# A gated two-memory recurrence in a Perceiver layer: features and factors in one block, tokens in time order

**Trace summary.** One profiled execution on the slowest core, in us unless ns is written; L12 is line 12 of the kernel. 1 busy time (PEld: TensorE's weight loads), 2 busy tenths in 40 slices (PEclk: granted clock), 3 DMA queues, 4 the chain that ended last, 5 costly groups with the idle time before them and its releaser, 6 DMA issues. The chain is left out here.

```text
span 1562.3 us, 35879 instructions
## 1 busy us (share of the span) xinstructions
PE 1258.3 (81%) x14310; PEld 838.0 (54%) x14310; DVE 1039.6 (67%) x2129; ACT 658.7 (42%) x1301; POOL 326.3 (21%) x404
## 2 busy tenths in 40 slices
PE   3589999999999999985900656678238999999998
PEld 2367777777777777764400233344134666666664
DVE  8456666666666666638499756766665666666665
ACT  3156666666666666660442300111023444444443
POOL 4322222222222222101039223445100000000000
PEclk9799999999999999997955757999568999999999
DMA  4344444344344433202000000000004333333332
GB/s 150 90 138 107 108 107 107 105 107 105 105 106 105 106 105 96 67 14 55 0 0 0 0 0 1 0 1 1 0 23 126 118 118 118 117 118 116 120 117 86
DMA packets 57010, 119.59 MB, mean 77 GB/s; under 512 B 14192, under 2 KB 27760, under 8 KB 56880
## 3 DMA queue, kind: packets, MB, share of 16 engines
q1 hardware_dynamic: 56880, 117.74, 27.3%
HBM read 74.94 MB, written 1.84 MB: 49 GB/s over the span
## 5 line engine op out<-in xcount | busy, mean ns | idle before, releaser
L474 DVE TENSOR_REDUCE mx<-bank 128x1 f32<-128x384 f32 (+1 forms) x512 | 283.0, 569 | 140.4 <-PE bank L601 139.9
L289 POOL TENSOR_TENSOR ctx<-rows_room,ctx 128x384 f16<-128x384 f32 (+1 forms) x128 | 121.0, 950 | 420.2 <-DVE ctx L463 413.2
L601 PE MATMUL bank<-kT,qblk 96*128 96x384 f16 (+1 forms) x512 | 171.4, 337 | 27.2 <-issue 21.4
L624 PE MATMUL bank<-qblk,kT 98*128 98x128 f16 (+1 forms) x1664 | 177.9, 220 | 9.2 <-ACT weights_room L382 6.8
L624 PEld LDWEIGHTS bank<-qblk,kT 98*128 98x128 f16 (+1 forms) x1664 | 125.4, 99 | 60.0 <-ACT qblk L387 9.6
L382 ACT ACTIVATE rows_room<-bank 128x384 f32<-128x384 f32 (+1 forms) x256 | 131.4, 515 | 38.5 <-PE bank L624 38.1
L382 ACT ACTIVATE weights_room<-bank 128x384 f32<-128x384 f32 (+1 forms) x256 | 129.7, 515 | 36.6 <-PE bank L624 35.7
L587 PE MATMUL bank<-wkvh,ctx 128*128 128x256 f16 (+1 forms) x832 | 144.1, 274 | 0.0
L1820 ACT ACTIVATE hidh<-hid 128x512 f16<-128x512 f32 x96 | 60.4, 629 | 197.9 <-DVE hid L1863 197.9
L468 DVE SCALAR_TENSOR_TENSOR kl<-bank,bk_scaled,kh 128x384 f16<-128x384 f32 (+1 forms) x128 | 80.7, 632 | 75.5 <-ACT kh L364 74.8
L581 PE MATMUL bank<-ctx,wkvh 128*128 128x384 f16 (+1 forms) x512 | 110.0, 337 | 9.0 <-POOL ctx L289 8.6
(11 more groups left out here) (296 smaller groups left out, 2301.1 us busy)
## 6 DMA issues: line engine op xcount, KB each, us to landing
rows_room<-in_ctxT_dram SPq DMA_DIRECT2D x32, 800.5 KB, 5.1
kT<-kh SPq DMA_DIRECT2D x256, 100.1 KB, 2.5
cw<-cw_rows SPq DMA_DIRECT2D x192, 128.0 KB, 2.5
kT<-kl SPq DMA_DIRECT2D x128, 100.1 KB, 2.4
wgu<-in_guT_dram SPq DMA_DIRECT2D x48, 256.0 KB, 2.7
wd<-in_downT_dram SPq DMA_DIRECT2D x48, 128.0 KB, 2.6
q_rows<-v SPq DMA_DIRECT2D x48, 32.0 KB, 1.8
ctx<-in_x_dram SPq DMA_DIRECT2D x1, 1024.0 KB, 6.6
```

The lines of the kernel that those rows point to most:

```text
L289: pool.tensor_tensor(ctx_hl[u][1][:, j, c0:c0 + w], raw[:, j, c0:c0 + w], ctx_hl[u][0][:, j, c0:c0 + w], ALU.subtract).then_inc(ctx_low, 1)
L474: dve.tensor_reduce(mx[:, h, p, n:n + 1], score[n % 2][:, 0:COLS[n][1]], AX.X, ALU.max).then_inc(mx_done, 1)
L601: pe.matmul(score[n % 2][:, 0:w], qblk[u][0:STACK, g, :, :].rearrange("p h q -> p (h q)"), kT[u][0:STACK, g, c0:c0 + w], start=True, stop= ...
L624: ins = pe.matmul(keyed[n % 2][0:rows, s * P:(s + 1) * P], kT[u][:, g, m0:m0 + rows], qblk[u][:, g, :, :].rearrange("p h q -> p (h q)"), s ...
```

**Old kernel.**

| what | us |
|---|---|
| median of 3 runs | 1565.47 (1562.04 to 1569.66) |
| profiled execution, its own time | 1564.02 |
| span of the profile | 1562.3 |
| attention and what follows it, to the features' first product on VectorE | 0 to 737.4 |
| `features` and `factors` | 737.4 to 889.3 |
| `scan` | 889.3 to 1116.4 |
| output of the memory, routing, experts | 1116.4 to the end |

**Computes.**

```python
k, v, q = _l2norm(x @ Wk), x @ Wv, _l2norm(x @ Wq)
alpha_fast = jnp.exp(8.0 * sigmoid(x @ Waf + baf) * log(sigmoid(fast_lambda) + 1e-08))   # alpha_slow likewise
importance = sigmoid(gelu(x @ ir_w1 + ir_b1) @ ir_w2 + ir_b2)
path_w = softmax(x @ pw_w + pw_b)                     # three weights for each token
neural_update = gelu(v @ nm_w1 + nm_b1) @ nm_w2 + nm_b2
def step(carry, inp):                                 # fH, sH: [b, d, d]; nS: [b, d]
    pred = (q_t @ fH + q_t @ sH) * 0.5
    surprise = sigmoid(sum((v_t - pred) ** 2))
    fH = af * fH + (1 - af) * surprise * k_t (v_t - k_t @ fH)^T
    sH = as * sH + (1 - as) * (importance > 0.5) * surprise * k_t (v_t - k_t @ sH)^T
    nS = nS + (surprise > 0.7) * (neural_update - nS) * 0.1
    out_t = pw[0] * (q_t @ fH) + pw[1] * (q_t @ sH) + pw[2] * nS
```

**Modification.** Tokens are put in time order (column = step x 16 + batch) when the normed input is turned. `features` and `factors` become one block, `memory_inputs`. Decays between steps are now running products of alpha, not exponentials of differences of sums; u is (alpha - 1) k, so signs turn in the scan. The path softmax is taken with tokens on the partitions (8 x 3 columns) and spread to all partitions by TensorE. GpSimd does nothing in this block, and in the scan only the scaling of z by the block's decay: all masks go to VectorE, the outputs' far part is copied by ScalarE, w is kept for all blocks, and the outputs' part within a half is added by VectorE after the last step. The output stage reads the scan's results through a view that goes back to batch order. The core of the diff:

```diff
-                dve.tensor_copy(t.yT[:, :, n * P:(n + 1) * P],
-                                bank[n][:, 0:DM].rearrange("p (j q) -> p j q", j=CI)).then_inc(moved, 1)
+                dve.tensor_copy(by_time[:, :, 2 * n:2 * n + 2, :],
+                                bank[n][:, 0:DM].rearrange("p (j b t) -> p j b t", j=CI, b=2)).then_inc(moved, 1)
...
-            pool.wait_ge(lg_exped, 1)
-            pool.tensor_tensor(top[:, :], lg[:, 0, :], lg[:, 1, :], ALU.add).then_inc(pool_done, 1)
...
+            def update(x):
+                dve.scalar_tensor_tensor(out=u[:, x, :], in0=al[:, x, :], scalar=-1.0, in1=kq[:, 0, :],
+                                         op0=ALU.add, op1=ALU.mult).then_inc(updates, 1)
+
+            def chains(x):
+                ux, ax, cx, zx = u4[:, x], al4[:, x], chain[:, x], zn4[:, x]
+                done.inc(dve.tensor_tensor(cx[:, :, 0:2 * BATCH], ux[:, :, 0:2 * BATCH], ax[:, :, BATCH:3 * BATCH], ALU.mult))
...
+            def pairs(dst, x, right):
+
+                for d in range(1, HALF):
+                    rows = (HALF - d) * BATCH
+                    i0 = (0, 0, HALF - 1, 2 * HALF - 3)[d] * BATCH
+                    left = (None, u4[:, x, :, 0:rows], chain[:, x, :, 0:rows], chain[:, x, :, 2 * BATCH:])[d]
+                    right_rows = right[..., d * BATCH:HALF * BATCH]
+                    if len(right.shape) == 4:
+                        left = left.unsqueeze(1).broadcast_to([P, 2, GROUPS, rows])
+                    last = done.inc(dve.tensor_tensor(dst[..., i0:i0 + rows], left, right_rows, ALU.mult))
...
+            k = place["paths", 0]
+            dve.wait_ge(pe_done, k + 1)
+            dve.tensor_tensor(lg[:, :, :], bank[k % 8][:, 0:3 * TILES].rearrange("p (n j) -> p n j", j=3),
+                              w.cols[:, 7:10].unsqueeze(1).broadcast_to([P, TILES, 3]), ALU.add).then_inc(took["dve"], 1)
...
-            dve.wait_ge(exped, 1)
-            for i, (s, r) in enumerate(PAIR_S):
-                last = md.inc(dve.tensor_tensor(f.cp[:, :, 0, i, :], f.cp[:, :, 0, i, :], u4[:, :, :, s], ALU.mult))
...
-            pool.wait_ge(exped, 2)
-            for i, (s, r) in enumerate(PAIR_O):
-                last = done.inc(pool.tensor_tensor(f.co[:, :, i, :], f.co[:, :, i, :], u4[:, :, :, s], ALU.mult))
...
 def scan(nc, c, m, f, s, bank):
...
-                    pool.wait_ge(w_ready, BLK * n + t + 1)
-                    last = done.inc(pool.tensor_tensor(
-                        tmpo[:, :, 0:cnt, :], co[:, :, i0:i0 + cnt, :, 2 * n + h],
-                        w[:, :, 0, :, t].unsqueeze(2).broadcast_to([P, 2, cnt, BATCH]), ALU.mult))
...
-                            pool.tensor_tensor(coef(n + 1, *it), raw[i % 2][:, :, :, :], own, ALU.mult).then_inc(x_masked, 1)
...
+                src = ring[q % 2][:, 0:3 * BATCH * width].rearrange("p (j b) -> p j b", b=BATCH)
+                own = (f.row_mask if kind == "cross" else f.half_mask)[:, :].unsqueeze(1).broadcast_to([P, 3 * width, BATCH])
+                dve.tensor_tensor(coef(n, kind, k, x).rearrange("p i t b -> p (i t) b"), src, own, ALU.mult).then_inc(x_out, 1)
...
+            dve.wait_ge(out_read, 2 * NB - 1)
+            out4 = m.out[:, :, :].rearrange("p x (g r) -> p x g r", g=GROUPS)
+            w_half = s.w_rows[:, :, 0, :, :, :].rearrange("p x n (h t) b -> p x (n h) (t b)", t=HALF)
+            for d in range(HALF):
+                rows = (HALF - d) * BATCH
+                i0 = PAIR_O.index((0, d)) * BATCH
+                for x in range(2):
+                    done.inc(dve.tensor_tensor(later_out[:, x, :, 0:rows], f.co[:, x, :, i0:i0 + rows], w_half[:, x, :, 0:rows],
+                                               ALU.mult))
+                dve.wait_ge(dve_done, done.n)
+                for x in range(2):
+                    own = out4[:, x, :, d * BATCH:HALF * BATCH]
+                    done.inc(dve.tensor_tensor(own, own, later_out[:, x, :, 0:rows], ALU.subtract))
+                dve.wait_ge(dve_done, done.n)
```

More of the change, by code:

```diff
@@ L853, in features @@
-        pool_weighted, pool_done = sem("f_pool_weighted"), sem("f_pool_done")
-        block = ctx.enter_context(nc.Block())
[L857 to L863, removed]
+        w_irb, lam8, neg_b = sb("w_irb", [P, P]), sb("lam8", [P, 2]), sb("neg_b", [P, 1])
@@ new lines, in memory_inputs @@
+        cp_ready, co_ready, summed, stored = sem("f_cp_ready"), sem("f_co_ready"), sem("f_summed"), sem("f_stored")
+        block = ctx.enter_context(nc.Block())
+        jobs = ([(n, h, "act") for n in ("af", "as") for h in range(2)]
+                + [("k", 0, "dve"), ("k", 1, "dve"), ("q", 0, "dve")]
+                + [(("norm", 0), h, "dve") for h in range(2)] + [("q", 1, "dve")]
+                + [("ir", h, "act") for h in range(2)] + [(("norm", 1), h, "dve") for h in range(2)]
+                + [("paths", 0, "dve")] + [("imp", h, "dve") for h in range(2)]
+                + [("v", h, "act") for h in range(2)]
+                + [(("spread", j), h, "dve" if j < 2 else "act") for j in range(3) for h in range(2)]
+                + [(("nm1", j), h, "act") for j in range(2) for h in range(2)] + [("nu", h, "act") for h in range(2)])
@@ L895, in _, with half, by_batch, free @@
+        def half(h):
+            return slice(CHUNK * h, CHUNK * h + CHUNK)
+        def by_batch(a, h):
+            return a[:, :].rearrange("p (b t) -> p t b", b=BATCH)[:, STEPS // 2 * h:STEPS // 2 * (h + 1), :]
         @block.tensor
         def _(pe):
-            def wait_for(e, n):
-                pe.wait_ge(took[e], n)
+            def free(k):
+                if k >= 8:
+                    if k - 8 < len(jobs):
+                        e, n = taken[k - 8]
+                        pe.wait_ge(took[e], n)
+                    else:
+                        pe.wait_ge(stored, k - 8 - len(jobs) + 1)
@@ L920, in _ @@
                 else:
                     pe.wait_ge(squared, 2 * name[1] + h + 1)
-                    parts = [(c.ones[:, :], sq[:, name[1], half])]
-                for i, (lhs, rhs) in enumerate(parts):
-                    ins = pe.matmul(b[:, :], lhs, rhs, start=(i == 0), stop=(i == len(parts) - 1))
+                    parts = [(b[:, :], c.ones[:, :], sq[:, name[1], half(h)], True, True)]
+                for out, lhs, rhs, first, last in parts:
+                    ins = pe.matmul(out, lhs, rhs, start=first, stop=last)
@@ L925, in _ @@
                 ins.then_inc(pe_done, 1)
+            for k, (kind, a, cols) in enumerate(chunks):
+                free(len(jobs) + k)
+                if kind == "cp":
+                    pe.wait_ge(cp_ready, 1 + a // cp_half)
+                else:
+                    pe.wait_ge(co_ready, 1 + (a + CHUNK - 1) // co_half)
+                pe.matmul(bank[(len(jobs) + k) % 8][:, :], c.ones[:, :], cols, start=True, stop=True).then_inc(summed, 1)
+        kq, oq, al, u, chain = m.kq, m.oq, m.al, m.u, m.chain
@@ L927, in _, with halves, first, second @@
+        def halves(a):
+            return a.rearrange("p x (g r) -> p x g r", g=GROUPS)
+        al4, u4, oq4, kq4 = halves(al), halves(u), halves(oq), halves(kq)
+        run4, zn4 = halves(held[:, :, :]), halves(f.zn[:, :, :])
+        def first(a):
+            return a[:, :, 0::2, :]
+        def second(a):
+            return a[:, :, 1::2, :]
+        def times(a, lo, hi):
+            return a[:, :, :, lo * BATCH:hi * BATCH]
         @block.scalar
@@ L946, in take, with square, inverse @@
                 ins.then_inc(took["act"], 1)
+            def square(n, h):
+                act.wait_ge(took["dve"], taken[place["kq"[n], h]][1])
+                act.activation(sq[:, n, half(h)], kq[:, n, half(h)], ACT.Square).then_inc(squared, 1)
+            def inverse(n):
+                act.wait_ge(took["dve"], taken[place[("norm", n), 1]][1])
+                act.activation(nrm[:, n, :], nrm[:, n, :], ACT.Ln).then_inc(nrm_log, 1)
+                act.wait_ge(nrm_log, n + 1)
+                act.activation(nrm[:, n, :], nrm[:, n, :], ACT.Exp, scale=-0.5).then_inc(nrm_inverse, 1)
@@ L949, in _ @@
             act.activation(lam8[:, :], w.cols[:, 10:12], ACT.Sigmoid).then_inc(lam_sig, 1)
-            for name, h, e in jobs:
-                if e == "act" and name != "nu":
+            act.wait_ge(lam_eps, 1)
+            act.activation(lam8[:, :], lam8[:, :], ACT.Ln).then_inc(lam_log, 1)
+            for name in ("af", "as"):
+                for h in range(2):
                     take(name, h)
-            act.wait_ge(lam_eps, 1)
-            act.activation(lam8[:, :], lam8[:, :], ACT.Ln).then_inc(logs, 1)
@@ L956, in _ @@
[L956 to L959, removed]
+            act.wait_ge(lam_scaled, 1)
+            act.wait_ge(took["act"], 4)
+            for x in range(2):
+                act.activation(al[:, x, :], al[:, x, :], ACT.Exp, scale=lam8[:, x:x + 1]).then_inc(decays, 1)
@@ L961, in _ @@
+            for h in range(2):
+                square(0, h)
+            square(1, 0)
```

(140 more changed lines are left out.)

464 lines of the change are left out of this document (150 added, 314 removed).

**Predicted.** VectorE was taken to bound the kernel between layer-norm and scan. 1565 - 80 (before the scan) - 15 (scan) + 12 (output sums) + 3 (strided reads, copies) = 1485, set to 1483 us for overlap; range 1464 to 1500.

**Effect.** New time over old: 0.9438, so faster.

The kernel after takes 1480.01 us (median of 4 runs, 1473.85 to 1482.15), beside 1567.42 us (median of 4) for the kernel before: a ratio of 0.9438, 95% interval 0.9415 to 0.9461. The profiled execution's span is 1476.2 us.

A forecast was written before the change was run, and what follows sets the result against it.

The forecast's parts named there:

- the overlap taken off: Whole sum: the new schedule's overlap may be a little better than the VectorE list, so 1483 us instead of 1485.
- What bound the old stretch: Layer-norm before the memory to the scan: VectorE binds, busy nearly throughout 152 us; TensorE has some 66 us of products.
- Contention in the factors: Before the scan: with GpSimd multiplying too, a VectorE multiply of 512 columns takes 2388 ns, as long as 2000 alone.
- The block's list and its waits: New block before the scan: VectorE work about 51 us, waits 8 and 6, end about 9; some 72 us in all.
- The first decays and keys: New block before the scan: VectorE waits 8 us for them.
- the norms: New block before the scan: 6 us of waiting for the two inverse norms.
- The scan: Scan steps: without GpSimd's output product beside residual updates, and with contiguous batches, about 25 us of VectorE go; 15 counted.
- the 10 us taken off: Scan: 15 us counted from about 25, for late blocks paced by TensorE's 28 large products and 16 masks back on VectorE.
- The tail: After the last scan step: output sums, 16 wide VectorE instructions, add 12 us on the end path.
- Behind the scan: Around the stages: strided reads and copies add 3 us.
- The slower case: New block at half TensorE clock (66 us become 130), moved masks delaying scan products 2 us a step: about 1650 us; slower 0.01.

**Why the prediction was right, and where terms that missed cancelled in part.**

The forecast was 1483 us, the measurement 1480.0. It was summed from four terms: 80 us less up to the scan, 15 less in its steps, 12 more for the outputs added at the end, 3 more for strided reads; 2 us were taken off for overlap. That the total came within 3 us is partly luck: the scan gave 11 us more than its term, and the stretch behind it, the start of the kernel and the overlap taken off gave back about half of it.

**Main cause.** VectorE has far less to do in the features and factors: 48.8 us of busy time in place of 120.9. From the first feature product to the scan's first square it takes 76.9 us in place of 156.0, 79 of the 86 us between the two profiles' spans. In the order in which they were undone, these 79 us are: 22.3 contention (with GpSimd's twenty products of co left out of the old kernel, VectorE's products of 512 columns fell from 2.37 to 1.07 us and the kernel from 1567.9 to 1544.1 us); 11.9 overlap (with VectorE made to finish the features first, the new kernel went from 1480.0 to 1490.2 us); and the remaining 45, by subtraction and so assuming that the parts add, are for the larger part fewer and contiguous columns and fewer rounds over them. VectorE's busy time agrees: 120.9 us, 95.2 without GpSimd's products of co, 48.8 in the new kernel. Some 8 us of these 46 are contention too: beside GpSimd's part of the path softmax, which is gone as well, two VectorE products of 1024 columns took 3.36 and 3.25 us where the same shape took 1.21 (4.2 us), and a copy and a scaling lost some 4 us more by an estimate. So of the 79 us about 30 are contention, 12 overlap and 37 less and more contiguous work; only the first 22.3 and the overlap were measured by a run of their own, and profiles of unchanged code differ by up to 2.7 us in this stretch.

**What bound the old stretch: right for half of it.** The forecast held VectorE busy nearly throughout the 152 us. That is so in the factors (busy for 66.2 of the 66.9 us from 803.1 on), but not in the features ahead of them (43.3 of 65.7 us). In the new block VectorE is busy for 48.8 of 68.5 us and TensorE for 64.4, so less VectorE work there need not shorten it further.

**Contention in the factors: right.** The forecast read it from a product of 512 columns that took as long as 2000 alone. The Trainium skill, "SBUF — State Buffer", section "Who interferes with whom", states that a VectorE instruction with two inputs in SBUF contends with a GpSimd instruction that reads SBUF. The trace agrees, with 2.37 us beside GpSimd and 1.07 without it. What remained above the 0.68 us of 512 contiguous columns goes with the view, which takes every fourth value. The same page, section "Door 1: The DMA port swizzle", states that accesses that cross to a new 16-byte line pay a penalty; 1.07 beside 0.68 us agrees with it, though no run here changed that stride alone.

**The block's list and its waits: nearly right, by errors that cancel.** The list of 51 us was 48.8. The first decays and keys cost 10.4 us of waiting where 8 were expected, the norms 0.7 where 6 were expected (0.2 for ScalarE's inverse, 0.45 for a product of TensorE). The scan's first instruction came at 805.1 us, 3 earlier than forecast. What the forecast lacked was the start of the scan: w is now kept for all blocks and cleared there, 4096 columns in 3.47 us behind 3.36 us of idle time. The first square came 8.4 us behind the first instruction in place of 2.1, so 6.3 us were given back. With only the first block of w cleared ahead of the first step, and 16 masks taken off VectorE in the same run, the first square came 2.1 us behind the first instruction and the kernel took 1470.9 us; clearing the rest then cost 1.8 us in the first block.

**The scan: the term was mis-sized, 26 us measured for 15 forecast.** The forecast laid the long residual updates (501 ns for 64 columns) on GpSimd's instructions beside them and counted 25 us of VectorE time for their going and the contiguous batches, less 10 for late blocks paced by TensorE and 16 masks that come back to VectorE. Four measurements of the 64 steps, and in brackets of the first six and the last two steps of the blocks (from square to square, so without the end of the last step):

| | GpSimd's product and addition beside | without them |
|---|---|---|
| old kernel, batches strided | 225.1 us (161.9 and 61.8) | 209.7 us (137.9 and 70.4) |
| new kernel, batches contiguous | 202.5 us (140.7 and 60.5) | 199.1 us (127.1 and 70.7) |

The contention is real in both kernels. In the first six steps GpSimd's two instructions cost 24 us in the old kernel and 9.5 to 13.6 in the new one, whose profiles with the scan unchanged spread from 127.1 to 131.2. It is smaller there because GpSimd's product takes 453 ns in place of 751 for 128 columns, and VectorE's update ends just behind it in every step. The forecast lacked what follows when they go: GpSimd's scaling of z then starts earlier and falls on VectorE's updates, prediction sums and squares. In one step of the new kernel the prediction sum and the square took 1.73 and 1.72 us beside it, and 0.31 and 0.17 where it came after them. That costs 8 to 10 us in the last two steps of the blocks, where it mostly falls, so that the net is 15.4 us in the old kernel (1567.9 to 1553.5 for the whole) and 3.4 in the new one (1482.1 beside 1480.0, within the intervals). With GpSimd still beside, the new form takes 22.6 us off. The token order makes VectorE's own instructions of 64 columns shorter (275 to 225 ns) and GpSimd's product too; these two effects were not measured apart, and GpSimd's share was a little lighter there than in the old kernel, since its masks had gone and its sum went to contiguous scratch. That scaling z behind the square would bring those 8 to 10 us to the new kernel is an estimate from the last two steps (70.7 beside 60.5 us); no run tried it by itself.

The other half of the miss is the 10 us taken off. With these 16 masks given to ScalarE as copies the steps fell by 2 us, 4 at most. In a step without a mask VectorE waits some 0.9 us for the sigmoid behind the square, and one mask of 0.55 us fits in there; where a step had two, taking the second away shortened it by up to 0.47 us (2.53 to 2.06). And the fifth to the seventh block, where TensorE has most to do, still gained 6.9 us together (89.9 to 83.0).

**The tail: right.** Twelve us were forecast, 12.1 measured as a difference and 12.8 as busy time; with the sixteen instructions left out, the kernel took 1462.7 us, 17.3 less, of which some 4 lie in stretches whose code is the same.

**Behind the scan: +5.6 us for +3, and part of it is not the change.** The strided reads cost 1.6 us (1.88 in place of 1.23 us for each of two sums, 1.02 in place of 0.69 for the comparison). Some 4 us belong to one profiled execution of the old kernel: from the output stage to the end it took 444.7 us, and its two variants 448.6 and 448.2 with the same code. Its granted clock there was higher, 0.63 in the first 52.7 us beside 0.53 in the variant without the products of co: at the router TensorE's products took 276 ns in the old kernel's profile and 422 in every other profile, two variants of the old kernel among them.

**The slower case did not come.** TensorE's granted clock in the new block was 0.95, that is mostly its 2.4 GHz level: it was busy for 64.4 of 68.5 us. In the old factors, where TensorE stood idle for 89 us ahead of its first sum, the granted clock was 0.61. So the new block did not run at half clock.

**What to carry to other kernels.**

Where two engines share work on the same data, look at the mean time of one instruction beside that of the same shape elsewhere; a factor of two with another engine busy points at contention, and leaving the neighbour's work out of one run measures it. Then look at what the neighbour still does: with its products gone it starts the rest sooner, and here that fell on the chain and gave back 8 to 10 us of what the products had cost. A sum over all steps hid this, a table step by step showed it. A layout that makes the inner dimension contiguous for one engine also shortened its neighbour's instructions here, and with them the contention, so measure such a move in the new layout. When work goes from inside a loop to ahead of it or behind it, price both ends, as here 6.3 us of clearing ahead of the loop and 12.8 us of sums behind it, against waits inside the loop in which it may have been free.

**What was not expected of the hardware.**

A memset of 4096 columns on VectorE, with nothing to wait for, had 3.36 us of idle time in front of it in each of the four profiles in which it stood; two memsets of 1792 columns had 0.32 us each. What the engine does in that time the trace doesn't show.
